# Edge features gathered a group at a time, 32 groups of them beside the edge matrices, and 128 paced scatters instead of 152

## The diff under test

`PE_COLS` goes from 168 to 192, so 128 columns are scattered, and scatter n waits until TensorE has placed a matching share of its columns. The edge numbers are worked out at the start of `edge_matrices`, and GpSimd gathers 32 of the 88 groups there, 28 in each attention. A group is 4 gathers, a wait until they have landed, and a store issued by GpSimd itself, over a ring of 2 buffers (before: 4, with the store on the sync engine's queue). The wait for the attention's exponentials is gone, as is the copy of the numbers.

```diff
-PE_COLS = 168
+PE_COLS = 192
...
+def placed_before(n):
+    return n * PE_COLS // (EC - PE_COLS) // UPDATE
...
     for n, c in enumerate(range(first, EC)):
         i, u = n // 16, n // 8 % 2
+        if placed_before(n):
+            pool.wait_ge(tile_placed, placed_before(n))
...
-def edge_matrices(nc, k):
+def edge_matrices(nc, k, features):
...
+    beside = Region(nc, r.at, ARENA_END - 4 * NB * D)
+    parts = Region(nc, beside.at, beside.end).take("number_parts", [P, 3, NT], F32)
+    features.places(nc, beside)
...
+        @block.gpsimd
+        def _(pool):
+            take_ids_apart(nc, k, pool, parts)
+            features.gather(pool, 0, GATHERED[0])
...
-    def gather(self, pool, l, exp_done):
-        ids, rows = self.ids, self.rows
-        first = l * LAYER_GROUPS
-        pool.tensor_copy(ids[:], k_ids(self.k, first)).then_inc(self.staged, 1)
-        gate(pool, self.staged, l + 1, self.passed)
-        for g in range(first, first + LAYER_GROUPS):
-            if g >= FRING:
-                gate(pool, self.saved[g % FRING], 16 * (g // FRING), self.passed)
-            for j in range(GT):
-                t = (g - first) * GT + j
-                if j % PACED == 0 and pace(t):
-                    gate(pool, exp_done, pace(t), self.passed)
-                pool.indirect_dma_start(out=rows[:, g % FRING, j * ED:(j + 1) * ED], out_offset=None, in_=self.a.edge_attr_128,
-                                        in_offset=bass.IndirectOffsetOnAxis(ap=ids[:, t:t + 1], axis=0)).then_inc(self.got[g % FRING], 16)
...
+    def gather(self, pool, first, end):
+        for g in range(first, end):
+            u, times = g % FRING, g // FRING
+            if times:
+                gate(pool, self.saved[u], 16 * times, self.passed)
+            for t in range(g * GT, (g + 1) * GT):
+                pool.indirect_dma_start(out=self.rows[:, u, t % GT * ED:(t % GT + 1) * ED], out_offset=None, in_=self.a.edge_attr_128,
+                                        in_offset=bass.IndirectOffsetOnAxis(ap=self.k.id_idx[:, t:t + 1], axis=0)).then_inc(self.got[u], 16)
+            gate(pool, self.got[u], 16 * GT * (times + 1), self.passed)
+            pool.dma_start(self.k.features_dram[g, :, :], self.rows[:, u, :]).then_inc(self.saved[u], 16)
+        for u in range(FRING):
+            gate(pool, self.saved[u], 16 * len(range(u, end, FRING)), self.passed)
+
+FRING = 2
+GATHERED = (32, 60, NG)
...
             for b in range(NB - len(low_late), NB):
                 beta_rest(b)
...
-            pool.wait_ge(x1_stored, 16 * NB)
-            pool.wait_ge(following.x_low_made, NB)
-            take_ids_apart(nc, k, pool, parts)
...
-            features.gather(pool, l, exp_done)
+            features.gather(pool, GATHERED[l], GATHERED[l + 1])
...
-            at.load_tiles(sp, 1)
-            kept = 0
-            for h in range(2, H + 1):
-                while kept < LAYER_GROUPS and pace((kept + 1) * GT - 1) < (h - 1) * NB - 2:
-                    features.keep(sp, l, kept)
-                    kept += 1
-                if h < H:
+            for h in range(1, H):
+                if h >= 2:
                     sp.wait_ge(scored, place["scores", (h - 1) * NB - 1] + 1)
-                    at.load_tiles(sp, h)
+                at.load_tiles(sp, h)
             sp.wait_ge(half_done, 2 * HALF * (H - 1))
             at.load_wo(sp, 0)
-            for i in range(kept, LAYER_GROUPS):
-                features.keep(sp, l, i)
-            features.all_saved(sp, l)
```

More of the change, by code:

```diff
@@ L197, in dense_behind, with scatter_edges @@
     return n if (column - early) % apart == 0 and n <= 2 * NB else None
-def scatter_edges(pool, first, edge_pos, rec, slots_dram, slots, scattered):
+def placed_before(n):
+    return n * PE_COLS // (EC - PE_COLS) // UPDATE
+def scatter_edges(pool, first, edge_pos, rec, slots_dram, slots, scattered, tile_placed):
     for n, c in enumerate(range(first, EC)):
         i, u = n // 16, n // 8 % 2
+        if placed_before(n):
+            pool.wait_ge(tile_placed, placed_before(n))
         if n % 8 == 0 and i:
@@ L324, in _ @@
             pool.wait_ge(prefilled, 16)
-            scatter_edges(pool, PE_COLS, pos3, k.rec, k.slots3_dram, P * NT, scattered)
+            scatter_edges(pool, PE_COLS, pos3, k.rec, k.slots3_dram, P * NT, scattered, tile_placed)
             for u in range(2):
@@ L774, in __init__, with places @@
         self.k, self.a = k, a
-        self.staged, self.passed = S("ids_staged"), S("features_passed")
+        self.passed = S("features_passed")
         self.got, self.saved = [S(f"features_got{u}") for u in range(FRING)], [S(f"features_saved{u}") for u in range(FRING)]
-    def places(self, nc, ids_at, rows_at):
-        self.ids = ids_at.take("ids", [P, LAYER_GROUPS * GT], U32)
+    def places(self, nc, rows_at):
         self.rows = rows_at.take("feature_rows", [P, FRING, GT * ED], F32)
-    def gather(self, pool, l, exp_done):
-        ids, rows = self.ids, self.rows
-        first = l * LAYER_GROUPS
-        pool.tensor_copy(ids[:], k_ids(self.k, first)).then_inc(self.staged, 1)
-        gate(pool, self.staged, l + 1, self.passed)
-        for g in range(first, first + LAYER_GROUPS):
-            if g >= FRING:
-                gate(pool, self.saved[g % FRING], 16 * (g // FRING), self.passed)
-            for j in range(GT):
-                t = (g - first) * GT + j
-                if j % PACED == 0 and pace(t):
-                    gate(pool, exp_done, pace(t), self.passed)
-                pool.indirect_dma_start(out=rows[:, g % FRING, j * ED:(j + 1) * ED], out_offset=None, in_=self.a.edge_attr_128,
-                                        in_offset=bass.IndirectOffsetOnAxis(ap=ids[:, t:t + 1], axis=0)).then_inc(self.got[g % FRING], 16)
@@ L798, in keep @@
[L798 to L804, removed]
-        for u in range(FRING):
[L807 to L820, removed]
@@ L823 @@
-LAYER_GROUPS = NG // LAYERS
-FRING = 4
-assert LAYERS * LAYER_GROUPS == NG and LAYER_GROUPS % FRING == 0
+    def gather(self, pool, first, end):
[8 more added lines that the diff above has]
+            pool.dma_start(self.k.features_dram[g, :, :], self.rows[:, u, :]).then_inc(self.saved[u], 16)
+        for u in range(FRING):
+            gate(pool, self.saved[u], 16 * len(range(u, end, FRING)), self.passed)
@@ L828, in layer0 @@
+FRING = 2
+GATHERED = (32, 60, NG)
+assert len(GATHERED) == LAYERS + 1
 def layer0(nc, k, a, following):
@@ L859, in layer0 @@
     y = k.alpha
-    parts = Region(nc, following.val_start - 4 * NP, following.val_start).take("number_parts", [P, 3, NT], F32)
     def high_of(s):
@@ L1292, in attend @@
     sums, inv = r.take("sums", [P, 2, NB, 2], F32), r.take("inv_s", [P, 2, NB, 2], F32)
-    features.places(nc, Region(nc, at.low_tiles_end + 4 * 3 * HALF * 2 * P, k.tail - 4 * KC * NP), r)
+    features.places(nc, r)
     flat = k.bank[:].rearrange("p b n -> p (b n)")
@@ L2785, in program @@
     sort_edges(nc, k, a)
-    edge_matrices(nc, k)
+    edge_matrices(nc, k, features)
     layer0(nc, k, a, first_layer)
```

## The computation

```python
edge_index = jnp.stack([src, dst])                      # 40000 edges, dst sorted
x = _layernorm(x + _L0_gnn_ref(x, wc, wn, bias, edge_index))   # sums of beta[dst] by src, divided by counts
x = _layernorm(x + _L1_gnn_ref(x, edge_index, ...))     # two layers of attention over the edges, 8 heads
x = _layernorm(x + _L2_gnn_ref(x, edge_index, edge_weight, W, b))
# layer 3:
edge_emb = edge_attr @ W_edge + b_edge                  # edge_attr_128: (40000, 128)
msg = jax.nn.relu(node_feats[src] + edge_emb)
aggr = jax.ops.segment_sum(msg, dst, num_segments=N)
...
x = _layernorm(x + _L3_gnn_ref(x, edge_index, edge_attr_128, ...))
```

## The kernel as it stood

| what | value |
|---|---|
| time, median of 3 runs | 2642.06 us |
| profiled execution, its own time | 2644.03 us |
| its span | 2642.3 us |
| busy: PE, DVE, ACT, POOL | 2420.6, 2053.9, 1713.1, 1034.3 us |
| scatters (L207) | 152, mean 1029 ns |
| gathers of edge features (L795) | 352, mean 944 ns |
| first matmul of the edge matrices, first of layer 0 | 290.75, 602.36 us |
| first scores of the first attention | 803.53 us |

### Its profile

How to read it: one execution, slowest core, us unless ns; L and a number is a source line. 1 busy time by engine, 2 the same in 40 slices (tenths; PEclk the granted TensorE clock), 3 DMA queues, 4 the chain that set the end, 5 groups by cost and what they waited for, 6 DMA issues and landing times. The chain is left out here.

```text
span 2642.3 us, 44495 instructions
## 1 busy us (share of the span) xinstructions
PE 2420.6 (92%) x12731; PEld 1923.5 (73%) x12731; DVE 2053.9 (78%) x4101; ACT 1713.1 (65%) x3755; POOL 1034.3 (39%) x975
## 2 busy tenths in 40 slices
PE   6999799998998999999999998798999999986887
PEld 3778455556798999758899995366777777765676
DVE  8789799998537888645588983766999999855757
ACT  1889788886626777514477871233999999835560
POOL 1776100005314555300355641114777777600311
PEclk9999899999999999999999998898999999988989
DMA  2004000003244544303455562125787777812101
GB/s 93 3 3 126 11 0 0 0 0 100 100 178 125 136 123 126 101 32 135 126 135 144 139 80 73 48 76 159 239 241 239 237 238 238 196 46 71 46 9 39
DMA packets 122225, 278.10 MB, mean 105 GB/s; under 512 B 24039, under 2 KB 38314, under 8 KB 122094
## 3 DMA queue, kind: packets, MB, share of 16 engines
q1 hardware_dynamic: 77806, 160.73, 19.1%
q0 software_dynamic: 44288, 115.70, 17.6%
HBM read 208.80 MB, written 59.43 MB: 102 GB/s over the span
## 5 line engine op out<-in xcount | busy, mean ns | idle before, releaser
L795 POOL DMA_INDIRECT feature_rows<-in_edge_attr,ids x352 | 332.1, 944 | 253.7 <-ACT p L1415 158.3
L2100 POOL DMA_INDIRECT x_got<-table_dram,src_idx x352 | 374.7, 1065 | 110.0 <-issue 81.6
L1460 DVE TENSOR_TENSOR pt_low<-bank,pt_high 128x640 fp32r<-128x640 f32 x320 | 263.0, 822 | 52.9 <-ACT pt_high L1423 51.6
L743 ACT ACTIVATE hot_rest<-hot_dst,slot_w 128x128 bf16<-128x128 bf16 x864 | 272.9, 400 | 42.6 <-DVE hot_dst L693 42.6
L1423 ACT CAST pt_high<-bank 128x640 fp32r<-128x640 f32 x320 | 220.4, 689 | 111.7 <-PE bank L1374 111.7
L2244 DVE TENSOR_TENSOR msg<-bank,x_got 128x512 f32<-128x512 f32 x352 | 237.5, 686 | 43.6 <-DMA x_got<-table_dram,src_idx 16.2
L1454 DVE CUSTOM_DVE_ANT_0 p<-bank,log_counts 128x1254 f32<-128x1254 f32 x160 | 232.8, 1455 | 13.7 <-PE bank L1357 13.6
L1374 PE MATMUL bank<-ident,p 128*128 128x128 f32 x1600 | 229.4, 275 | 2.3 <-DVE pt_low L1460 2.3
L1415 ACT ACTIVATE p<-p,bound 128x1254 f32<-128x1254 f32 x160 | 215.6, 1347 | 8.8 <-DVE bound L1454 8.8
L1385 PE MATMUL bank<-pt_high,val 128*128 128x256 f32 x800 | 211.6, 299 | 0.9 <-DVE agg_t L1466 0.9
L2224 DVE SCALAR_TENSOR_TENSOR msg_low<-msg,msg_high 128x512 fp32r<-128x512 f32 x308 | 210.3, 684 | 0.0
(11 more groups left out here) (435 smaller groups left out, 6191.8 us busy)
## 6 DMA issues: line engine op xcount, KB each, us to landing
features_dram<-feature_rows SPq DMA_DIRECT2D x88, 256.0 KB
edge_got<-features_dram SPq DMA_DIRECT2D x88, 256.0 KB
qk_dram<-qk_high SPq DMA_DIRECT2D x16, 640.0 KB, 2.9
qk_dram<-qk_low SPq DMA_DIRECT2D x16, 640.0 KB, 4.2
keys<-qk_dram SPq DMA_DIRECT2D x32, 320.0 KB, 4.7
queries<-qk_dram SPq DMA_DIRECT2D x32, 320.0 KB, 6.8
queries_low<-qk_dram SPq DMA_DIRECT2D x32, 320.0 KB, 8.4
acc_a<-zeros SPq DMA_DIRECT2D x1, 6400.0 KB, 31.1
```

The source lines that it names most:

```text
L743: last = act.activation(hot_rest[:, u, j, q, :], hot_dst[:, u, :, j], ACT.Copy, scale=k.slot_w[:, 1 + q, bass.ds(tile0 + j, 1)])
L795: pool.indirect_dma_start(out=rows[:, g % FRING, j * ED:(j + 1) * ED], out_offset=None, in_=self.a.edge_attr_128, in_offset=bass.IndirectO ...
L1460: dve.tensor_tensor(p_low[:, made % 3, :, columns], unit(2 * n + u).rearrange("p (j n) -> p j n", n=P), p_high[:, made % 3, :, columns].bi ...
L2100: pool.indirect_dma_start(out=xg[:, g % XRING, j, :], out_offset=None, in_=k.table_dram, in_offset=bass.IndirectOffsetOnAxis(ap=k.src_idx[ ...
```

## On the chip

Slower: a run takes 0.95% more time than it did.

The changed kernel takes 2668.51 us (median of 8 runs, 2665.88 to 2671.08) beside 2642.51 us for the kernel before in the same comparison: the ratio is 1.0095, with a 95% interval of 1.0084 to 1.0107. It is slower by some 25 us. The profiled execution took 2667.84 us, with a span of 2666.1.

A forecast was written before the change was run, and what follows sets the result against it. The prediction took TensorE or what feeds it to set the pace where the change acts. It summed 2642 + 24.5 (columns) + 3 (VectorE's lost slots) - 1.7 (attentions' ends) = 2668 us, range 2656 to 2686.

The forecast's parts named there:

- The columns: Placement of the edge records: 24 more columns are 120 matmuls at 0.204 us each, lengthening it by 24.5 us.
- the shares were balanced: Placement: GpSimd's last scatter done at 275.59 us, TensorE's end at 274.76, so moving work lengthens the longer share.
- TensorE or what feeds it: Where the change acts, this was said to set the pace: 1.02 us per column of five matmuls.
- The way to no loss: Placement: fewer dense scatters, columns at 0.90 us, 192 cost 173 us, ending at 2642 us; faster 0.05, same 0.06.
- The pacing: Placement: the scatters' end is no longer last, and pacing ties it to the columns anyway; no size given.
- The gathers beside the edge matrices: Edge matrices: gathers free if GpSimd ends first, about 280 us in a stage of 310; 3 us added for VectorE's lost slots.
- The attentions: Only their ends gain: the wait after the second falls from 3.64 us towards the first's 1.92, giving 1.7 us back.

## Review

### Why the prediction was right

The kernel is slower because 24 more columns are placed by engines that were already at work without a break until the placement's end: its last matmul comes 25.6 us later (300.32 instead of 274.76 us), and everything behind it moves along. With 192 columns in the kernel before, and nothing else changed, it took 2662.54 us (ratio 1.0083, 1.0066 to 1.0099); with the features moved and 168 columns it took 2639.89 us (0.9997, 0.9987 to 1.0006). The whole change measures 1.0095, 2668.51 us where 2668 were forecast.

**The columns, 24.5 us forecast.** The step was: 147 placing matmuls in 30.02 us make 1.02 us a column, and scatters and columns ended together (275.59 and 274.76 us), so the longer share sets the end. The placement's end moved by 25.6 us, and by 24.9 with the columns alone. Reading the cost of a column from its steady pace held. That the shares were balanced held only for the last scatter and the last matmul: behind the scatters the slots are read back from HBM, and for that VectorE still waited 4.90 us in the kernel before.

**Which engine gives the pace.** The forecast left it at "TensorE or what feeds it", and took the number from TensorE's rows, so it had the cost of a column without its cause. The cause is what feeds TensorE: ScalarE makes 3.5 of the five weighted one-hot matrices of a column, one every 0.292 us, which is 1.02 us. In the changed kernel's stretch from 210 to 270 us ScalarE is busy 59.91 of 60 us and TensorE 56.93, its weight loads 47.48. With one product per column taken from ScalarE alone, and TensorE's matmuls as they were, the placement ended 14 us earlier (286.37 instead of 300.32) and VectorE became the full engine. The page "Trainium Kernel Development and Optimization" of the Trainium skill, section Performance Expectations, calls matmul busy time a bad metric of how close a kernel is to its roofline, because matmuls are pipelined, and names MFU (the share of the peak arithmetic that the kernel reaches) and the busy share of weight loads as the good ones. The trace agrees: TensorE is 95% busy by its matmuls and 79% by its weight loads, and it was not the limit.

**The way to no loss.** The rival was that the scatters slow the columns, so that fewer of them give the time back. It fell: with 16 scatters instead of 128 the placement ended at 300.15 us instead of 300.32, and the kernel took 2665.84 us. Scatters do slow VectorE, but VectorE had room: in the stretch from 210 to 270 us it is busy 57.28 us beside 40 scatters and 55.38 beside none.

**The pacing, which the forecast gave no price.** The forecast said that the scatters' end is no longer the last one, and that the pacing (scatter n waits for a matching share of TensorE's columns) ties it to the columns anyway. This step was wrong, by about 3.6 us. Unpaced, the scatters are issued by 243 us; paced, they end with the columns, the read-back of the slots comes behind them, and VectorE waits 3.13 us for it. Without the pacing the edge matrices started at 311.40 us instead of 314.99, and the kernel took 2664.41 us. The total was not hurt, because the kernel before had that wait too (4.90 us) and the pacing keeps most of it: against the kernel before, 24 columns moved the placement's end by some 25 us, and the fewer scatters could have given 4 to 5 of them back. That the forecast was met within 1 us is partly luck: the columns alone, unpaced, cost 21.7 us (2662.54 against 2640.89), and the wait that the forecast left out makes up much of the rest.

**The gathers beside the edge matrices, 3 us forecast.** The stage, from the first matmul of the edge matrices to the first of layer 0, takes 314.21 us instead of 311.61. GpSimd's group takes 7.81 us (forecast 8) and it is done 46 us ahead. VectorE's one-hot of the sources goes from a mean of 327 to 339 ns beside them. The other runs bear the term out: without the gathers the stage took 311.61 us, and 311.77 in the kernel with the columns alone; in the changed kernel and four variants of it, all with these gathers, it took between 312.63 and 316.15 us, one profiled execution each. That is 1 to 4.5 us.

**The attentions, 1.7 us back.** The forecast was that the wait in front of TensorE's first work behind the second attention falls from 3.64 us to the 1.92 of the first. It fell to 1.92 us, and that behind the first stayed at 1.92. But with the gathers as before and only the columns changed it was 2.40 us, so the gain is 0.5 to 1.7 us. With 64 gathers fewer in each the attentions are no shorter, as forecast; with the features moved and the old placement they took 304.30 and 304.37 us, beside 303.98 and 305.99 before. Why they took 3 and 1.6 us longer in the changed kernel's profiled execution is not shown. In all, moving the features changed the time by nothing that can be measured, so the terms of 3 and -1.7 us, 1.3 together, stand within the noise.

### What to carry to other kernels

When two engines share a job and end together, moving work from one to the other lengthens it by the receiver's cost of that work, however idle the rest of the chip is. Take that cost from the steady pace in the trace, and then look, in that stretch, for the engine whose operations start without a gap (here ScalarE). That one, and not the engine that is busiest over the whole span (here TensorE, 2445.7 of 2666.1 us), is where work must be taken away. And let the side that hands its result over by a DMA end early: pacing it to the end puts its read-back on the path (here 3.6 us).

### What the runs showed of the hardware that was not expected

GpSimd's scatters cost VectorE something and ScalarE next to nothing (its products have a mean of 393 ns beside them and 388 without). In the stretch from 210 to 270 us VectorE's one-hot of a column has a mean of 302 ns beside 40 scatters and of 245 ns beside none; here are the groups of VectorE in that stretch, first the changed kernel, then the same kernel with 16 of its 128 scatters (busy us, mean ns, idle before).

```profile
L432 DVE TENSOR_SCALAR col_hot<-row,slot_row 125x128 bf16<-125x128 f16 x62 | 18.7, 302 | 0.1
```

```profile
L433 DVE TENSOR_SCALAR col_hot<-row,slot_row 125x128 bf16<-125x128 f16 x62 | 15.2, 245 | 0.1
```

With half as many scatters in the same stretch (20, in the changed kernel without the pacing) the mean lies between them, at 273 ns. The page "SBUF — State Buffer" of the Trainium skill, section "SBUF: two separate sides", warns that a VectorE operation in a two-port mode can keep GpSimd from writing its DMA descriptors. These rows show a delay on VectorE's side, 57 ns a product; whether GpSimd is also held back no run here shows. The delay did not reach the placement's end (300.32 us with 128 scatters, 300.15 with 16): ScalarE, busy 59.91 of 60 us there, set the pace.
